# Rotary transfers on ScalarE's queue, and GpSimd's bias sums in the fourth step of a unit: an audio tower on eight cores

## The chip, the cores and the metric

One Trainium2 chip; the program runs on 8 of its cores, each on its own eighth of the batch, and no core talks to another. The time is the device time of the slowest core in microseconds (us). Each core has five engines that run their own instruction streams and meet only at semaphores: TensorE (PE; PEld is its weight load), VectorE (DVE), ScalarE (ACT), GpSimd (POOL) and SyncE (SP), which here only issues transfers. ScalarE can issue transfers too, from its own queue (SPq and ACTq in the rows).

## The reference

The input holds 128 sequences of 125 frames with 40 features. After the first stage each sequence has 121 tokens of 128 features.

```python
h = tok(x)                                # 5-frame convolution, relu, batch norm over all tokens
h = h + attn(layernorm(h))                # latent attention, 8 heads, causal, with rotary parts
h = h + ffn(layernorm(h))                 # 8 experts, all computed, the two best weighted per token

def attn(x):
    cq  = layernorm(x @ W_dq)  * q_g  + q_b
    ckv = layernorm(x @ W_dkv) * kv_g + kv_b
    q = concat(cq @ W_uq, rope(cq @ W_qr))      # 16 + 2 columns a head
    k = concat((ckv @ W_ukv)[:, :128], rope(x @ W_kr))
    ...                                         # softmax over earlier tokens, times v, times W_o

def expert(x):                                  # each of 8
    q, k, v = split(x @ Wqkv.T + bqkv)
    ctx = softmax(q @ k.T / 4) @ v @ Wo.T + bo
    x = layernorm(x + ctx) * g1 + be1
    h = gelu(gelu(x @ W1.T + bf1) @ W2.T + bf2)
    return layernorm(x + h) * g2 + be2
```

## The kernel before

Each core computes the statistics of the batch norm over all 128 sequences (the first 56 us), and then its own 16 sequences in four groups of four. A group passes nine attention units: unit 0 is the latent attention, units 1 to 8 are the experts' (expert e is unit e + 1). A unit has four steps, b = 0 to 3, one for each sequence. After the units come the eight feed-forward parts of the experts.

The program runs in turns. Turn q holds units 1 to 8 of group q, 32 steps, then the four steps of unit 0 of the next group n = q + 1, then the feed-forward parts of group q, beside which units 1 and 2 of the next group are prepared. The last turn has no next group (`ahead` is false). In the code of a turn a place is written (e, b): (6, 1) is the second step of expert 6, which is unit 7; (8, b) are the steps of the next group's unit 0.

Every engine has its own function `turn`, in which the order of its instructions is written out by hand; engines wait only on semaphores (`wait_ge`). TensorE in a step computes the scores of the step after it (`score_max`, L441, for the row maximum, which VectorE takes at L1093), its own scores again by key (`scores_by_key`, L458 and L468), and the weighted sums of the step before (`weigh`, L489), and then extra work by place (`more`): projections for the unit two ahead (L517), the output projection (L498), transposes of the normalized tokens (L504). ScalarE takes the exponentials in two halves (`exps`, L822), the reciprocals by logarithm and exponential (`reciprocals`, L832 and L835, after every second step), and extra work by place. VectorE's residual (L1267), normalization (`standardize`, L1082) and the sum into `acc` (L1300) lie between its row maxima.

Scores are computed from bfloat16 parts: q and k are split into three parts each (top, mid, low), and six pairs of parts are laid side by side in `q_stack` and `k_stack`, 96 rows. The parts are written by ScalarE (`top`, L848, and `mid`, L855) and by GpSimd (`low`, L307). SyncE copies them to their rows, twelve transfers a unit (`stack_up`, L349). There are two stacks; unit 0 and the odd units use the first. Unit 0 has twelve more rows for the rotary columns: VectorE computes them (`a_rotate`), ScalarE takes their top and mid parts (`r_tops` at (5, 3), `r_mids` at (6, 0)), GpSimd the low ones (`r_lows` at (6, 0)), and SyncE copies them in twelve transfers (`stack_rotary`, L362). In its turn SyncE issues `stack_up` for units 3 to 8, then `stack_rotary` for the next group, then `stack_up` for the next group's units 0, 1 and 2. `stack_up` first waits until the scores of the unit that used this stack last are done (`b_done`); for the next unit 0 this is unit 7. TensorE waits for all of these in the `score_max` of a unit's first step, which for the next unit 0 stands in place (7, 3).

GpSimd computes for each unit the sum of the tokens and the expert's output bias (`xbo`, L1445, four instructions), once the residual of the expert before has read the old sum. It also makes the `rest` and `low` parts and the reciprocal roots (L1391). Its loop over the steps has no wait of its own; a step is only a place in the order in which its instructions are written out.

Of the kernel before, what the change touches and what calls it, by code (L numbers as in the profile page):

```python
# [39 lines left out]
G = 4  # L40
# [3 lines left out]
E, F = 8, 512  # L44
# [3 lines left out]
ROPE = D // 8  # L48
# [13 lines left out]
HP = 32  # L62
# [27 lines left out]
def build_program(nc, args, x_dram, out):  # L90

    with ExitStack() as ctx:
# [224 lines left out]
        def _(sp):  # L317
# [59 lines left out]
            def turn(q, ahead):  # L377

                for unit in range(3, UNITS):
                    stack_up(q, unit)  # L380
                if ahead:
                    stack_rotary(q + 1)
                    for unit in range(3):
                        stack_up(q + 1, unit)
                if ahead:
                    sp.wait_ge(acc_done.sem, acc_done.at(q, E))
                    send(q, 0, G, out_sent.sem)
                else:

                    sp.wait_ge(half_done, 1)  # L390
                    send(q, 0, G // 2, half_sent)
                    sp.wait_ge(acc_done.sem, acc_done.at(q, E))
                    send(q, G // 2, G, out_sent.sem)
# [406 lines left out]
        def _(act):  # L800
# [62 lines left out]
            def r_mids(n):  # L863

                act.wait_ge(r_rest.sem, r_rest.at(n, 1))
                act.activation(r_part[1][0:2 * HP, :], rotary_left[0:2 * HP, :], ACT.Copy).then_inc(r_mid.sem, 1)
# [35 lines left out]
            def a_xT_out(n, i):  # L902

                act.wait_ge(z1T_done.sem, z1T_done.at(n, 1))
                act.activation(xT[:, :], bank(i), ACT.Copy).then_inc(xT_done.sem, 1)

            def first():

                for p in range(SETS):
                    act.wait_ge(s_bnst[p].sem, s_bnst[p].at(STAT_GROUPS // SETS, 0))  # L910
                act.wait_ge(zeroed, 1)
                act.wait_ge(mla_consts, 16 * len(MLA_CONSTS))
                exp_log_table()
                a_h_tok(0)
                a_x0T(0)
                a_latents(0)
                top(0, 0, 0, 5)
                top(0, 0, 1, 7)
                mid(0, 0, 0)
                mid(0, 0, 1)  # L920
                r_tops(0)
                r_mids(0)
                a_v_out(0)
                for b in range(G):
                    exps(0, 0, b, b)
                    if b:
                        reciprocals(0, 0, b - 1, b - 1)
                reciprocals(0, 0, G - 1, G - 1)
                a_xT_out(0, 5)
                top(0, 1, 0, 6)  # L930
                top(0, 1, 1, 7)
                v_evac(0, 0, 5)
                mid(0, 1, 0)
                mid(0, 1, 1)
                top(0, 2, 0, 4)
                mid(0, 2, 0)
                top(0, 2, 1, 6)
                mid(0, 2, 1)

            def turn(q, ahead):  # L940
# [16 lines left out]
                def more(e, b):  # L957
# [22 lines left out]
                        r_tops(n)  # L980
                    if ahead and (e, b) == (6, 0):
                        r_mids(n)
                    if ahead and (e, b) == (E - 1, 1):
                        a_v_out(n)

# [394 lines left out]
        def _(pool):  # L1380
# [36 lines left out]
            def turn(q, ahead):  # L1417
# [4 lines left out]
                def more(e, b):  # L1422
# [11 lines left out]
                        low(pool, *after, 0)  # L1434
                    if split and b == 2:
                        low(pool, *after, 1)
                    if e < E and b == 2:
                        if e == 0:

                            pool.wait_ge(z1_done.sem, z1_done.at(q, 1))  # L1440
                        if e == 0 and q == 0:
                            pool.wait_ge(bias_done, 1)
                        pool.wait_ge(res_done.sem, res_done.at(q, e))
                        for i in range(G):
                            ins = pool.tensor_tensor(tok(xbo, i), tok(x_tok, i), wslice("bo_rows", e)[0:T], ALU.add)  # L1445
                        ins.then_inc(xbo_done.sem, 1)
# [106 lines left out]
```

## Time and profile before

| what | value |
|---|---|
| time, median of three runs | 959.56 us (959.24 to 961.09) |
| the profiled execution | 966.19 us |
| its span, first to last instruction, core 2, the slowest | 964.4 us (cores: 950.1 to 964.4) |
| mean granted clock of TensorE, core 2 | 0.947 |
| TensorE busy | 869.9 us, 90% of the span |
| VectorE busy | 570.5 us, 59% |
| ScalarE busy | 527.6 us, 55% |
| GpSimd busy | 290.7 us, 30% |

Issuing a transfer isn't counted as busy. The granted clock is the share of TensorE's full clock that it was given. A row of a timeline shows start and duration, engine, line, operation, the tiles out and in, a count where several are merged, and in brackets the idle time of the engine before it with what ended it. The first turn's last two experts run from about 249 to 277 us on core 2.

### The profile page before, as it was taken

The numbers are of one execution on the slowest core, as the hardware profiler recorded it, in microseconds if no ns is written. First come the engines' busy times: TensorE is split into PE (matmuls) and PEld (weight loads), VectorE is DVE, ScalarE is ACT, GpSimd is POOL, SyncE is SP. The second block draws the span as 40 slices with busy tenths as digits, with TensorE's granted clock in tenths as the row PEclk, the third lists the DMA queues.
The fourth block names the chain that finished last, engine by engine and source line by source line (L and its number), as shares of the span: only waits on it lengthen the run. The fifth ranks groups of instructions, "written<-read, shape, count | busy, mean of one in ns | idle before, by whom it ended". The sixth has DMA issues, their size and how long they took to land.

```text
span 964.4 us, 25233 instructions; the slowest of 8 cores (950.1 to 964.4 us)
## 1 busy us (share of the span) xinstructions
PE 869.9 (90%) x9992; PEld 611.2 (63%) x9992; DVE 570.5 (59%) x1625; ACT 527.6 (55%) x958; POOL 290.7 (30%) x355
## 2 busy tenths in 40 slices
PE   6975667999999999999999998999999999897996
PEld 2432446778785558877865577878754677785443
DVE  2343324776754687776636778766456776564346
ACT  2432136667645566666555676666456666654432
POOL 0002013454510254453302444443113445431001
PEclk9985678999999999999999999999999999998887
DMA  5793104433220133433200333424002242420000
GB/s 120 181 284 131 39 25 107 120 93 97 73 63 1 29 96 84 116 86 104 72 2 13 86 93 86 111 66 114 21 0 63 73 116 75 120 69 1 1 0 11
DMA packets 70796, 73.36 MB, mean 76 GB/s; under 512 B 8199, under 2 KB 67607, under 8 KB 70423
## 3 DMA queue, kind: packets, MB, share of 16 engines
q1 hardware_dynamic: 70391, 71.61, 28.1%
q8 instruction: 80, 1.31, 0.6%
q14 instruction: 37, 0.30, 0.1%
q10 hardware_dynamic: 288, 0.14, 0.1%
HBM read 16.45 MB, written 0.99 MB: 18 GB/s over the span
## 4 chain that ended last, share of the span: by engine, by line
PE 70%; DVE 11%; SPq 8%; ACT 4%; issue 3%; DMA 2%; POOL 1%; POOLq 0%; DVEq 0%; ACTq 0%
PE psum L732 11%; PE psum L783 11%; PE psum L489 9%; PE psum L517 6%; PE psum L406 6%; PE psum L441 6%; SPq L349 5%; PE psum L458 5%; PE psum L468 5%; DVE z_tok L1082 4%; PE psum L498 3%; SPq L362 3%; DVE neg_max L1093 3%; PE psum L530 2%; PE psum L564 2%
## 5 line engine op out<-in xcount | busy, mean ns | idle before, releaser
L822 ACT ACTIVATE probs<-psum 121x484 f32<-121x484 f32 x288 | 151.7, 575 | 107.3 <-PE psum L468 106.6
L1093 DVE TENSOR_REDUCE neg_max<-psum 121x8 bf16<-121x968 f32 x144 | 167.4, 1162 | 52.6 <-PE psum L441 31.9
L1391 POOL TENSOR_TENSOR rstd<-veps,minus_half 121x4 f32<-121x4 f32 x64 | 64.7, 1011 | 306.7 <-DVE veps L1077 306.7
L1005 ACT ACTIVATE h1T<-psum,ecols 128x484 f32<-128x484 f32 x128 | 83.9, 664 | 96.5 <-PE psum L732 93.1
L783 PE MATMUL psum<-h1T,w 128*128 128x484 f32 x256 | 129.5, 594 | 0.0
L732 PE MATMUL psum<-x1T,w 128*128 128x484 f32 x256 | 129.3, 596 | 0.0
L441 PEld LDWEIGHTS psum<-k_stack,q_stack 96*121 96x121 bf16 (+1 forms) x1152 | 82.9, 139 | 58.0 <-issue 29.9
L441 PE MATMUL psum<-k_stack,q_stack 96*121 96x121 bf16 (+1 forms) x1152 | 92.6, 225 | 29.4 <-DVE neg_max L1093 14.3
L458 PE MATMUL psum<-q_stack,k_stack 96*121 96x121 bf16 (+1 forms) x1152 | 113.5, 222 | 0.0
L468 PE MATMUL psum<-ident_b,neg_max 121*121 121x121 bf16 x1152 | 112.7, 221 | 0.8 <-DVE neg_max L1093 0.8
L468 PEld LDWEIGHTS psum<-ident_b,neg_max 121*121 121x121 bf16 x1152 | 91.2, 137 | 3.5 <-DVE neg_max L1093 1.1
L458 PEld LDWEIGHTS psum<-q_stack,k_stack 96*121 96x121 bf16 (+1 forms) x1152 | 90.4, 138 | 3.5 <-issue 1.6
L489 PE MATMUL psum<-probs,v_one 121*32 121x121 f32 x2304 | 90.1, 274 | 0.5
L732 PEld LDWEIGHTS psum<-x1T,w 128*128 128x128 f32 x256 | 50.6, 199 | 57.8 <-issue 57.2
L489 PE MATMUL psum<-probs,ones 121*32 121x121 f32 x2304 | 86.3, 266 | 0.0
L299 POOL TENSOR_TENSOR q_left<-q_left,q_part 128x484 f32<-128x484 f32 x36 | 39.9, 1108 | 119.3 <-ACT q_part L848 119.3
L783 PEld LDWEIGHTS psum<-h1T,w 128*128 128x128 f32 x256 | 47.8, 198 | 43.3 <-issue 42.9
L1068 DVE BATCH_NORM_STATS2 st<-psum 121x6 f32<-121x128 f32 x128 | 28.5, 285 | 66.8 <-PE psum L512 66.8
L1082 DVE TENSOR_SCALAR z_tok<-s_tok,mv,rstd 121x128 f32<-121x128 f32 x128 | 67.0, 583 | 1.1 <-POOL rstd L1391 1.1
L1105 DVE TENSOR_TENSOR h1T<-psum,recip 128x242 f32<-128x242 f32 x64 | 26.2, 410 | 66.7 <-ACT recip L835 66.7
L406 PE MATMUL psum<-x1T,conv_w 80*128 80x484 f32 (+1 forms) x128 | 55.9, 599 | 9.5 <-DMA cols<-in_cols 9.5
L489 PEld LDWEIGHTS psum<-probs,ones 121*32 121x32 f32 x2304 | 63.8, 110 | 0.0
(141 smaller groups left out, 1338.2 us busy)
## 6 DMA issues: line engine op xcount, KB each, us to landing
q_stack<-q_part SPq DMA_DIRECT2D x216, 121.0 KB, 2.4
k_stack<-k_part SPq DMA_DIRECT2D x216, 121.0 KB, 2.4
x1T<-in_x SPq DMA_DIRECT2D x16, 468.8 KB, 4.7
w<-in_w SPq DMA_DIRECT2D x2, 2048.0 KB, 15.7
out<-acc SPq DMA_DIRECT2D x3, 242.0 KB
wo<-in_wo SPq DMA_DIRECT2D x1, 512.0 KB, 5.6
bo_rows<-in_bo_rows SPq DMA_DIRECT2D x1, 512.0 KB, 8.0
wq<-in_wq SPq DMA_DIRECT2D x1, 512.0 KB, 6.6
```

Source lines behind the costliest of these rows:

```text
L406: m = pe.matmul(bank(g % SETS), c_["conv_w"][0:n * D_IN, j * D:(j + 1) * D], x[0:n * D_IN, first_seq:first_seq + G, shift:shift + T], star ...
L441: m = pe.matmul(psum[0:T, h // HG, (h % HG) * T:(h % HG + 1) * T], head(q_stack[par], h, b, n), head(k_stack[par], h, b, n), start=h % HG ...
L458: pe.matmul(at[:, h * T:(h + 1) * T], head(k_stack[par], half * HG + h, b, n), head(q_stack[par], half * HG + h, b, n), start=h == 0, stop ...
L468: m = pe.matmul(at[:, h * T:(h + 1) * T], neg_max[b % 2][0:T, half * HG + h:half * HG + h + 1].to_broadcast([T, T]), ident_b[0:T, 0:T], st ...
L489: m = pe.matmul(psum[HP * j:HP * (j + 1), 7, col_at:col_at + T], of, probs[b % 2][0:T, h * T:(h + 1) * T], start=g == 0, stop=g == 1, skip ...
L732: pe.matmul(bank(c), const["w1"][:, e * F + c * D:e * F + (c + 1) * D], x1T[:, e * C:(e + 1) * C], start=True, stop=True).then_inc(up_done ...
L783: m = pe.matmul(bank(4 + e % 2), const["w2"][:, e * F + c * D:e * F + (c + 1) * D], h1T[:, c * C:(c + 1) * C], start=c == 0, stop=c == FC - 1)
L822: act.activation(probs[b % 2][0:T, half * C:(half + 1) * C], psum[0:T, 2 + half, 0:C], ACT.Exp, scale=MLA_SCALE if unit == 0 else EXP_SCAL ...
L1005: act.activation(h1T[:, c * C:(c + 1) * C], bank(c), ACT.Gelu, bias=ecol(f"bf1_{c}", e)).then_inc(gelu1_done.sem, 1)
L1082: ins = dve.tensor_scalar(dst, src, t_mv[0:T, 2 * i:2 * i + 1], t_rstd[0:T, i:i + 1], ALU.subtract, ALU.mult)
L1093: dve.tensor_reduce(neg_max[b % 2][0:T, :].rearrange("p (a h) -> p a h", a=2), psum[0:T, 0:2, 0:C].rearrange("p a (h k) -> p a h k", h=HG) ...
L1391: pool.tensor_tensor(dst[0:T, 0:m], src[0:T, 0:m], minus_half[0:T, 0:m], ALU.pow).then_inc(rstd_sig.sem, 1)
```

## The change

The transfers of the rotary rows inside the turns leave SyncE's stream: `stack_rotary` stays only in `first`, for the first group. ScalarE issues them instead, in parts (side 0 is q, side 1 is k): the top part of q, three transfers, at (6, 1); the top part of k, three, at (6, 2); the mid parts of both, two and two, at (6, 3); the low parts of both, one and one, at (7, 0). They stand at the end of these places of ScalarE's stream, behind its other work of the step and ahead of the next step's exponentials. Each part waits for its source and for the scores that last read those rows.

In GpSimd's stream the block that makes the bias sums is written out where b is 3 instead of 2.

```diff
@@ SyncE, turn @@
                 if ahead:
-                    stack_rotary(q + 1)
                     for unit in range(3):
                         stack_up(q + 1, unit)
@@ ScalarE, new function @@
+            def stack_rotary_part(n, side, part):
+
+                ready = (r_top, r_mid, r_low)[part]
+                act.wait_ge(ready.sem, ready.at(n, 1))
+                act.wait_ge(b_done.sem, b_done.at(n, -STEPS + G))
+                for i, pair in enumerate(PAIRS):
+                    if pair[side] == part:
+                        act.dma_start((q_stack, k_stack)[side][0][STACK + i:STACK_R:len(PAIRS), :],
+                                      r_part[part][side * HP:side * HP + ROPE, :]).then_inc(rotary_in.sem, 16)
@@ ScalarE, turn, more @@
                     if ahead and (e, b) == (6, 0):
                         r_mids(n)
+                    if ahead and e == 6 and b in (1, 2):
+                        stack_rotary_part(n, b - 1, 0)
+                    if ahead and (e, b) == (6, 3):
+                        stack_rotary_part(n, 0, 1)
+                        stack_rotary_part(n, 1, 1)
+                    if ahead and (e, b) == (7, 0):
+                        stack_rotary_part(n, 0, 2)
+                        stack_rotary_part(n, 1, 2)
@@ GpSimd, turn, more @@
                     if split and b == 2:
                         low(pool, *after, 1)
-                    if e < E and b == 2:
+                    if e < E and b == 3:
                         if e == 0:
                             pool.wait_ge(z1_done.sem, z1_done.at(q, 1))
                         ...
                     if ahead and (e, b) in ((0, 3), (2, 3), (3, 3)):
                         ahead_power(n, {0: 0, 2: 1, 3: 2}[e])
```

## Rows read from the trace of the kernel before

**Rows 1.** the page's part 4: the chain that ended last, by engine

```profile
PE 70%; DVE 11%; SPq 8%; ACT 4%; issue 3%; DMA 2%; POOL 1%; POOLq 0%; DVEq 0%; ACTq 0%
```

**Rows 2.** waits of TensorE on cores 2, 3, 4: us in total, times, longest

```profile
PE psum L441 <- DMA k_stack<-k_part: 3.3, 3, 1.9
...
PE psum L441 <- DMA k_stack<-k_part: 2.8, 4, 1.1
...
PE psum L441 <- DMA k_stack<-k_part: 5.1, 3, 2.3
```

**Rows 3.** timeline, TensorE, ends of three turns: start us, us, instructions, [idle before]

```profile
274.14 0.63 PE L441 MATMUL psum<-k_stack,q_stack 108*121 108x121 bf16 x8 [1.03 <-DMA k_stack<-k_part]
...
475.24 0.63 PE L441 MATMUL psum<-k_stack,q_stack 108*121 108x121 bf16 x8 [0.36 <-DMA k_stack<-k_part]
...
478.55 0.61 PE L441 MATMUL psum<-k_stack,q_stack 108*121 108x121 bf16 x8
...
677.80 0.64 PE L441 MATMUL psum<-k_stack,q_stack 108*121 108x121 bf16 x8 [1.86 <-DMA k_stack<-k_part]
...
682.68 0.61 PE L441 MATMUL psum<-k_stack,q_stack 108*121 108x121 bf16 x8
```

**Rows 4.** busy time by stretch, TensorE first; PEclk is the granted clock

```profile
677.80:682.70 4.90, 4.90 (x63) 4.23 (x64) 1.79 (x4) 1.15 (x2) 0.03 (x1) 0.65 0.01 3
```

**Rows 5.** timeline, SyncE's queue, end of the first turn

```profile
262.42 0.61 SPq L362 DMA_DIRECT2D q_stack<-r_part  x1
263.07 0.61 SPq L362 DMA_DIRECT2D k_stack<-r_part  x1
...
271.65 0.55 SPq L349 DMA_DIRECT2D k_stack<-k_part  x1
```

**Rows 6.** timeline, GpSimd, third step of unit 7, first turn

```profile
261.21 1.70 POOL L1445 TENSOR_TENSOR xbo<-x_tok,bo_rows 121x128 f32<-121x128 f32 x4
```

**Rows 7.** timeline, VectorE, the same stretch and after it

```profile
260.17 2.42 DVE L1082 TENSOR_SCALAR z_tok<-s_tok,mv,rstd 121x128 f32<-121x128 f32 x4
...
267.47 0.68 DVE L1300 TENSOR_TENSOR acc<-psum,h_tok 121x512 f32<-121x512 f32 x1
...
289.49 1.11 DVE L1082 TENSOR_SCALAR z_tok<-s_tok,mv,rstd 121x128 f32<-121x128 f32 x4
```

**Rows 8.** timeline, TensorE, the same stretch

```profile
260.39 0.39 PE L468 MATMUL psum<-ident_b,neg_max 121*121 121x121 bf16 x4
...
263.71 0.66 PE L441 MATMUL psum<-k_stack,q_stack 96*121 96x121 bf16 x8 [0.34 <-DVE neg_max L1093]
...
268.78 1.14 PE L498 MATMUL psum<-wo,h1T 128*121 128x128 f32 x8
```

**Rows 9.** transfers by line: ns min/median/max of the issue, first and last start

```profile
L362 SPq DMA_DIRECT2D q_stack<-r_part x24: 609/609/693, 101.0 to 665.7; - x24
...
L329 SPq DMA_DIRECT2D x1T<-in_x x16: 324/325/456, 0.7 to 55.6; - x16
...
L807 ACTq DMA_DIRECT2D conv_w<-in_conv_w x1: 412/412/412, 0.7 to 0.7; - x1
```

**Rows 10.** the page's part 5: ScalarE's exponentials, busy, mean ns of one

```profile
L822 ACT ACTIVATE probs<-psum 121x484 f32<-121x484 f32 x288 | 151.7, 575 | 107.3 <-PE psum L468 106.6
```

**Rows 11.** timeline, ScalarE, units 7 and 8, first turn

```profile
256.96 0.58 ACT L870 ACTIVATE v_one<-psum 121x512 f32<-121x512 f32 x1
257.57 1.04 ACT L822 ACTIVATE probs<-psum 121x484 f32<-121x484 f32 x2
...
263.41 0.75 ACT L948 ACTIVATE x1T<-psum,ecols 128x484 f32<-128x484 f32 x1 [1.95 <-PE psum L504]
264.92 1.04 ACT L822 ACTIVATE probs<-psum 121x484 f32<-121x484 f32 x2 [0.75 <-PE psum L468]
266.31 0.37 ACT L832 ACTIVATE log_sums<-psum 128x242 f32<-128x242 f32 x1 [0.35 <-PE psum L489]
```

**Rows 12.** timeline, SyncE's queue at the kernel's start

```profile
0.74 1.31 SPq L329 DMA_DIRECT2D x1T<-in_x  x3
```

## The prediction, made before the result was known

> **What bounds the kernel now.** I read the chain that ended last first, then the waits of TensorE, and then the timelines of all engines around the end of a turn. TensorE carries 70% of the chain; the next shares are VectorE's 11% and 8% of SyncE's queue [rows 1]. So the kernel is bound by TensorE, and another engine counts where TensorE waits for it. The change touches one such place: the step before the attention unit of the next group, three times in the kernel (the last turn has no group ahead). There TensorE waits for the stacked copies of q and k. On core 2, the slowest, the three waits make 3.3 us, on core 3, the second slowest, 2.8 (four waits), on core 4 5.1 [rows 2]. On core 2 they are 1.03, 0.36 and 1.86 us [rows 3]. After the longest, TensorE stands at a granted clock of 0.65 for 4.9 us [rows 4], a mixture of its two levels, 2.4 and 1.2 GHz: from this score_max to the next it takes 4.88 us (677.80 to 682.68), against 3.31 us (475.24 to 478.55) in the turn before, which had no fall [rows 3]. The fall cost 1.57 us.
>
> SyncE's queue shows why these waits exist. The last of the twelve rotary issues ends at 263.68, the next unit's twelve follow without a gap, and the last of these starts at 271.65 [rows 5]; with 2.4 us to landing, that is 274.1, where TensorE starts in [rows 3]. TensorE, though, had no work waiting for only 1.03 us: without the queue it would have started at 273.11.
>
> **Part 1, GpSimd.** The bias sums are generated in the fourth step instead of the third. A step of this loop is no wait, only a place in the order in which the instructions are written out. Behind the sums in the third step stands nothing, and ahead of them in the fourth nothing (the power for the group ahead comes after them in both). So GpSimd gets the same instructions in the same order, behind the same semaphores: 0 us, by reading. For the rival below I note what lies there: the four sums run from 261.21 to 262.91 [rows 6], beside four normalizing instructions of VectorE that take 2.42 us; four of them with GpSimd idle take 1.11 [rows 7].
>
> **Part 2, what it takes away.** Twelve issues by 0.65 us (0.609 each [rows 9] and about 0.04 between them), 7.8 us, leave SyncE's queue. They don't all come back: the twelve issues of the next unit's stack wait until the scores of the last step of unit 7 are done, at 260.39 + 0.39 = 260.78 [rows 8]. They then end at about 268.7 and land at 271.1, 2 us ahead of TensorE's 273.11. So the gain is all of the wait, and no more: on core 2 3.25 us, and 1.57 us if the clock stays up; together 4.8.
>
> **Part 2, what it adds.** ScalarE's queue issues 3, 3, 4 and 2 of these transfers, behind its work of the second, third and fourth step of unit 7 and the first of unit 8, and waits ahead of each part (two waits, about 0.06 us each by the gaps of SyncE's queue). Nothing new is waited for: the top and mid parts are ScalarE's own, and SyncE issued the low part at 262.42 [rows 5], straight behind the part before, where ScalarE asks after 269. What is paid is the time of ScalarE's sequencer, with the exponentials queued behind it, and behind these TensorE's weighted sums and the reciprocals on which VectorE's normalization waits. No trace shows a transfer of this kind issued by ScalarE. The nearest rows: the same kind on SyncE takes 0.609 us, one load from DRAM on ScalarE 0.412, loads on SyncE 0.325 when alone [rows 9]. The kind of the transfer sets it more than the engine, so I take 0.65 us with the gap; the low bound is 0.45. A second unknown is whether an issue runs while ScalarE's last instruction is still computing. Two exponentials of 575 ns [rows 10] take 1.04 us from the first's start to the second's end [rows 11], though a wait stands between them, so the sequencer works ahead; I take it that an issue starts when the instruction ahead of it has started, and keep "after its end" as the other bound.
>
> The sum for turn 0, step by step:
> - Second step: the value copy starts at 256.96; three issues and two waits make 2.07 us, so the next exponentials start at 259.03 instead of 257.57 [rows 11]: 1.46 us late. The reciprocals behind them are as late, then VectorE's normalization (from 260.17 [rows 7]) and its row maximum, for which TensorE already waits 0.34 us at 263.71 [rows 8]. That chain has no slack: TensorE is 1.46 us late here.
> - Third step: three issues end at about 263.4. The exponentials behind them are needed by 266.5. Nothing is lost; ScalarE idles 1.95 us there [rows 11].
> - Fourth step: x1T starts at 263.41 + 1.46 = 264.87; four issues and four waits, 2.84 us, end at 267.71. The exponentials would have started at 264.92 + 1.46 = 266.38, so they are 1.33 later still, and TensorE, which wants the first half at 268.13, gets it at 268.3: 0.2 us more.
> - First step of unit 8: the logarithm (266.31 [rows 11]) starts at 268.7, 2.4 late; acc, which ends at 268.15 [rows 7], ends at 270.5. The output projection, at 268.78 [rows 8], is due at 270.46: about 0.1 more. The last two issues end at 270.6 and land at about 273.0; they delay exponentials that TensorE wants later.
>
> Together TensorE is 1.8 us late when it comes to the next group's scores, at 274.9, and finds everything landed. Three turns cost 5.4 us. Core 2 pays 5.4 and gets back 4.8: +0.6 us. Core 3 gets back 2.8: +2.6. I take +1.1, nearer to core 2, which ended 3.4 us after core 3. The profiled execution took 966.19 us (span 964.4), 0.7% over the median of 959.56 of the runs shown; a difference of this size carries over as it is: 967.3 against that execution, 960.7 against the median.
>
> **Bounds.** Low: 0.45 us an issue with 0.04 between them, hidden as above. The second step is then 3 x 0.49 + 0.12 - 0.61 = 0.98 late and the later ones add nothing; the shifted normalization may lie less beside the sums of GpSimd, up to 0.33 us (the last of its four instructions, (2.42 - 1.11) / 4). Three turns cost 1.9 to 2.9, against 4.8: -1.9 to -2.9. High: 0.65 us, and nothing hidden. The second step is 2.07 late, x1T ends at 266.1, the exponentials start at 268.95, and acc ends 3.7 late at 271.8: the projection slips by 3.1. Three turns cost 9.2: +4.4.
>
> **The rivals.**
> 1. Issues are cheap on ScalarE (the low bound): 959.56 - 1.9 = 957.7, down to 956.6. For it speaks the 0.412 us row, against it that this is another kind of transfer.
> 2. Slower: ScalarE's issues hide behind nothing. 964.0. Place: the second step of unit 7, the exponentials at 257.57. It decides from 1.6 us a turn, where the cost passes 4.8.
> 3. TensorE's clock falls at the new wait. In the forecast it idles 1.5 us more ahead of 263.71; after 1.86 us in [rows 3] it fell, after 1.03 it didn't. Once in each turn, at 1.57, that adds 4.7: 965.4.
 If each issue waited for one of the other queue, four would take 5.4 us, x1T at 264.87 would release the exponentials at 270.3, acc would end at about 273, and the projection would slip by 4.4 us: 13.2 - 4.8 = +8.4, 968.0. The trace speaks against it: at the start SyncE's three issues took 1.31 us [rows 12] while ScalarE issued its two loads (the first 0.412 us from 0.7 [rows 9]); alone, three by 0.325 with gaps make 1.06. They slow each other by a quarter, and don't exclude each other.
> 5. Part 1 does move the sums away from the normalization. Then up to 28 units (seven in each of four turns) would gain up to 1.31 us, 37 us: 923. The order of the instructions speaks against it.
>
> The Trainium skill (Perfetto Trace Analysis, DMA Optimizations) advises to balance transfers over the issuing engines where one queue is solid with issues. The queue here is solid [rows 5], but by the sum above TensorE waits for it only 1 us a turn, and the other engine is not free.
>
> **How the numbers follow.** Forecast 0.48, rival 1 0.22, rival 2 0.15, rival 3 0.07, rival 4 0.05, rival 5 0.03. The predicted time is the forecast's, 960.7; its own range is 959.2 (core 2 with the 0.33 of each turn gained) to 962.2 (core 3). With both bounds and rival 3 the range is 956.6 to 965.6. About 0.2% (1.9 us) is what a measurement of this kernel can tell from no change. Faster: two thirds of rival 1, rival 5 and a little of the forecast, 0.22. Slower: rivals 2 to 4 and a quarter of the forecast, 0.38. The same: 0.40.
>
> **What would show it.** In the profile after, the wait of TensorE for k_stack should be gone in the three places, SyncE should pause between two stacks, and its next stack should start when the scores of unit 7 end. ScalarE should show 36 issues; their duration (0.6 or 0.45) and the start of the exponentials behind them (1.5 us late, 1 or 2) decide between forecast and rivals 1 and 2. TensorE's wait for neg_max ahead of the first step of unit 8 should be about 1.5 us longer. GpSimd's instructions should stand in the same order, the four normalizing instructions still take about 2.4 us. The forecast is wrong if ScalarE's issues shift no exponentials, if TensorE waits for the rotary rows themselves, or if the clock falls in each turn.

## The result, and the profile after

| | before | after |
|---|---|---|
| median | 959.42 us (958.58 to 962.44) | 964.63 us (960.97 to 967.76) |
| ratio, 95% interval | | 1.0049 [1.0033, 1.0065] |
| profiled execution | 966.19 us | 965.79 us |
| span of its slowest core | 964.4 us, core 2 | 962.9 us, core 3 |

The change makes the kernel slower, by 0.3 to 0.7%. The forecast was 960.7 us, with no change beyond 0.2% as the likeliest case; the measured 964.63 us lies inside the predicted range of 956.6 to 965.6. Two later comparisons of the same pair gave 1.0055 [1.0017, 1.0094] and 1.0023 [0.9962, 1.0083]. Executions in which the cores of one die took over 1% longer than those of the other, at a lower clock, are left out of all ratios and of the table in the last section.

By the page, SyncE's queue has left the chain and TensorE has taken its share. From the page of after, the chain that ended last by engine (before: [rows 1]):

```profile
PE 77%; DVE 10%; ACT 5%; issue 3%; DMA 2%; SPq 1%; POOL 1%; ACTq 1%; POOLq 0%; DVEq 0%
```

So the queue was relieved as meant. What was paid stands around the end of a turn, and the first one on core 3 is read here. Its times run 0.22 us ahead of those of core 2 in [rows 3] to [rows 11]: unit 0's query projection starts at 250.24 on core 2 before and at 250.02 here. "Late" below is the start after plus 0.22 minus the start before.

The issues themselves, all of the program; the columns are line, queue, tiles, count, and least, median and longest duration in ns:

```profile
L913 ACTq DMA_DIRECT2D q_stack<-r_part x18: 620/620/1117, 256.5 to 678.2; - x18
L913 ACTq DMA_DIRECT2D k_stack<-r_part x18: 620/620/646, 260.9 to 679.0; - x18
```

The timeline of ScalarE and its queue (start us, us, engine, line, operation, tiles, count, and in brackets the idle time before):

```profile
256.22 0.61 ACT L854 ACTIVATE q_part<-q_left 128x484 bf16<-128x484 f32 x1 [1.36 <-POOL q_left L299]
256.46 1.12 ACTq L913 DMA_DIRECT2D q_stack<-r_part  x1
256.73 0.58 ACT L869 ACTIVATE v_one<-psum 121x512 f32<-121x512 f32 x1
257.61 1.27 ACTq L913 DMA_DIRECT2D q_stack<-r_part  x2
258.99 1.04 ACT L821 ACTIVATE probs<-psum 121x484 f32<-121x484 f32 x2 [1.68 <-PE psum L488]
...
264.46 0.75 ACT L957 ACTIVATE x1T<-psum,ecols 128x484 f32<-128x484 f32 x1 [0.51 <-PE psum L503]
264.52 1.27 ACTq L913 DMA_DIRECT2D q_stack<-r_part  x2
265.89 1.27 ACTq L913 DMA_DIRECT2D k_stack<-r_part  x2
267.26 1.04 ACT L821 ACTIVATE probs<-psum 121x484 f32<-121x484 f32 x2 [2.04 <-PE psum L488]
268.18 0.38 ACT L831 ACTIVATE log_sums<-psum 128x242 f32<-128x242 f32 x1
```

An issue takes 0.62 us and the next starts 0.65 us after it. It runs beside the activation ahead of it: the first one starts at 256.46, before the value copy has started. What it delays is the activation behind it. The exponentials of the second step start 1.64 us late (258.99 + 0.22 - 257.57, [rows 11]), those of the fourth step 2.56, and the logarithm of unit 8's first step 2.09. The brackets name TensorE for these idle times, because the profile counts no issuing; TensorE had been done before. The 1.12 us of the first issue belong to the first turn: there the first one takes 1.12 to 1.26 us on every core, in the two later turns 0.65.

VectorE, same stretch:

```profile
261.25 0.41 DVE L1122 TENSOR_TENSOR h1T<-psum,recip 128x242 f32<-128x242 f32 x1 [2.37 <-ACT recip L834]
261.58 1.86 DVE L1099 TENSOR_SCALAR z_tok<-s_tok,mv,rstd 121x128 f32<-121x128 f32 x4
263.36 1.15 DVE L1110 TENSOR_REDUCE neg_max<-psum 121x8 bf16<-121x968 f32 x1
...
269.03 0.41 DVE L1122 TENSOR_TENSOR h1T<-psum,recip 128x242 f32<-128x242 f32 x1 [2.60 <-ACT recip L834]
269.36 0.68 DVE L1317 TENSOR_TENSOR acc<-psum,h_tok 121x512 f32<-121x512 f32 x1
```

TensorE, same stretch:

```profile
250.02 1.08 PE L516 MATMUL psum<-y,mla_uq 64*128 64x484 f32 x2
...
261.76 0.62 PE L488 MATMUL psum<-probs,v_one 121*32 121x121 f32 x16 [1.03 <-issue]
...
264.57 0.66 PE L440 MATMUL psum<-k_stack,q_stack 96*121 96x121 bf16 x8
...
267.88 0.43 PE L457 MATMUL psum<-q_stack,k_stack 96*121 96x121 bf16 x4 [0.20 <-ACT probs L821]
...
269.70 0.62 PE L488 MATMUL psum<-probs,v_one 121*32 121x121 f32 x16 [0.69 <-DVE h1T L1122]
...
270.67 1.13 PE L497 MATMUL psum<-wo,h1T 128*121 128x128 f32 x8
...
275.34 0.63 PE L440 MATMUL psum<-k_stack,q_stack 108*121 108x121 bf16 x8 [0.35 <-DVE neg_max L1110]
```

TensorE stops in three new places: 1.03, 0.20 and 0.69 us. It is 1.08 us late at the row-maximum scores of 264.57 ([rows 8]: 263.71) and 2.11 at the output projection of 270.67 ([rows 8]: 268.78). At the next group's scores the wait for `k_stack` of 1.03 us [rows 3] has become one of 0.35 us for the row maximum: 0.68 us came back, and 275.34 is 1.42 late.

SyncE's queue, same stretch:

```profile
254.46 0.55 SPq L349 DMA_DIRECT2D k_stack<-k_part  x1
260.87 1.80 SPq L349 DMA_DIRECT2D q_stack<-q_part  x3
262.77 3.44 SPq L349 DMA_DIRECT2D k_stack<-k_part  x3
...
269.49 0.62 SPq L349 DMA_DIRECT2D k_stack<-k_part  x1
```

It pauses from 255.01 to 260.87, as forecast, and starts when the scores of unit 7 end. Its twelve issues end at 270.11, which with the offset is 1.6 us after the 268.7 of the forecast; the one long issue in the row of 3.44 us makes this difference (the three of the row ahead of it take 1.80, and 3.44 - 1.80 = 1.64). Nothing waits for it.

To compare kernels, one stage is taken from the timeline of TensorE: from the start of unit 0's query projection (250.02 above) to the first feed-forward matmul behind it (293.43), for each of eight cores and three turns. "To L580" ends at the first matmul of unit 0's values (`mla_uv`), right behind the output projection; "to scores" at the next group's row-maximum scores (275.34 above). Medians, and for the whole stage the mean, in us:

| kernel | to L580 | to scores | whole stage, mean (least to most) | three turns |
|---|---|---|---|---|
| before | 19.51 | 23.97 | 42.46 (41.26 to 44.84) | 127.4 |
| after | 21.69 | 25.40 | 43.67 (43.22 to 45.24) | 131.0 |
| e1_sums_only | 19.51 | 23.41 | 42.10 (41.25 to 46.30) | 126.3 |
| e2_no_rotary_transfers | 19.51 | 23.22 | 41.28 (41.25 to 41.33) | 123.8 |
| e3_second_step_three | 20.59 | 24.29 | 42.58 (41.86 to 45.03) | 127.7 |
| e4_third_step_three | 19.51 | 23.21 | 41.28 (41.25 to 41.42) | 123.8 |
| e7_late_six | 20.41 | 24.12 | 42.44 (42.13 to 44.38) | 127.3 |
| e6_issues_twice | 21.62 | 25.33 | 43.55 (43.22 to 44.77) | 130.6 |
| e5, e9, e10 (idle gaps) | 19.51 | 23.22 | 41.28 (41.25 to 41.33) | 123.8 |
| e8, e11 (the change again) | 21.62 | 25.33 | 43.54 (43.21 to 45.09) | 130.6 |

Before the change, a turn that doesn't wait for a transfer needs 23.21 us to the scores and 41.28 for the whole stage; this is the floor. The change removes what lies above the floor, 1.2 us a turn on the mean, and adds 2.4 on the mean (2.2 to L580 by the medians). The profile of e1, whose turns are those of before, has 42.10 in place of 42.46, so the part above the floor is 0.8 to 1.2 us a turn.

### The profile page after: what moved, and what is told of

It is laid out like the page before. It is cut to its first block, busy times and chain, and to the rows that moved or that the text cites. A ratio compares the mean times of both kernels' runs of the same rounds, so it can differ in the third digit from the quotient of the medians.

```text
span 962.9 us, 25239 instructions; the slowest of 8 cores (954.6 to 962.9 us)
## 1 busy us (share of the span) xinstructions
PE 868.0 (90%) x9992; PEld 612.1 (64%) x9992; DVE 570.0 (59%) x1625; ACT 526.8 (55%) x958; POOL 290.2 (30%) x355
## 4 chain that ended last, share of the span: by engine, by line
PE 77%; DVE 10%; ACT 5%; issue 3%; DMA 2%; SPq 1%; POOL 1%; ACTq 1%; POOLq 0%; DVEq 0%
PE psum L731 11%; PE psum L488 11%; PE psum L782 11%; PE psum L516 7%; PE psum L440 7%; PE psum L457 5%; PE psum L467 5%; PE psum L405 5%; PE psum L497 4%; DVE z_tok L1099 4%; DVE neg_max L1110 3%; PE psum L529 3%; PE psum L563 2%; ACT probs L821 2%; PE psum L511 2%
## 5 line engine op out<-in xcount | busy, mean ns | idle before, releaser
L731 PE MATMUL psum<-x1T,w 128*128 128x484 f32 x256 | 126.9, 586 | 0.0
L782 PE MATMUL psum<-h1T,w 128*128 128x484 f32 x256 | 126.1, 580 | 0.0
L1099 DVE TENSOR_SCALAR z_tok<-s_tok,mv,rstd 121x128 f32<-121x128 f32 x128 | 65.0, 567 | 1.1 <-POOL rstd L1408 1.1
```

Of the source, the lines that this page charges most:

```text
L731: pe.matmul(bank(c), const["w1"][:, e * F + c * D:e * F + (c + 1) * D], x1T[:, e * C:(e + 1) * C], start=True, stop=True).then_inc(up_done ...
L782: m = pe.matmul(bank(4 + e % 2), const["w2"][:, e * F + c * D:e * F + (c + 1) * D], h1T[:, c * C:(c + 1) * C], start=c == 0, stop=c == FC - 1)
L1099: ins = dve.tensor_scalar(dst, src, t_mv[0:T, 2 * i:2 * i + 1], t_rstd[0:T, i:i + 1], ALU.subtract, ALU.mult)
```

## The experiments

Ratios are to runs of the kernel before on the same chip, with the 95% interval.

**The bias sums alone.** The change without its part for ScalarE:

```diff
-                    if e < E and b == 2:
+                    if e < E and b == 3:
```

> Part 1 of the change alone: the bias sums are written out in the fourth step. Theory A (a step is no wait, so GpSimd's stream is the same): 959.4 us, ratio 1.000, GpSimd's sums still directly behind the low part of k, the four normalizing instructions beside them still about 2.4 us. Theory B (the sums do move, away from or towards other work): the sums start some 3 us later in each unit and the time moves by over 0.2%, down to 923 us where the normalization gets its 1.3 us a unit back, or up by the 5 us of the whole change.

Measured: 1.0001 [0.9966, 1.0037]. The order on GpSimd is that of [rows 6], the four sums directly behind the `low` parts. Its timeline (core 3; L1445 are the sums):

```profile
261.44 1.10 POOL L307 TENSOR_TENSOR k_part<-k_left,k_part 128x484 bf16<-128x484 f32 x1
262.50 1.68 POOL L1445 TENSOR_TENSOR xbo<-x_tok,bo_rows 121x128 f32<-121x128 f32 x4
```

A step of this stream without a wait between it and the next moves nothing. Part 1 is nothing, and rival 5 is out.

**No rotary transfers in the turns at all**, neither on SyncE nor on ScalarE:

```diff
@@ SyncE, turn @@
-                    stack_rotary(q + 1)
@@ TensorE, score_max @@
-                        pe.wait_ge(rotary_in.sem, rotary_in.at(q, rotary_in.n))
+                        pe.wait_ge(rotary_in.sem, rotary_in.at(0, rotary_in.n))
@@ ScalarE, r_tops @@
-                act.wait_ge(rotary_in.sem, rotary_in.at(n, 0))
+                act.wait_ge(rotary_in.sem, rotary_in.at(min(n, 1), 0))
```

> The relief alone: in the turns nobody issues the rotary transfers (12 of them, in each of three turns), so unit 0 of groups 1 to 3 scores with the rotary rows of group 0; SyncE's queue is as in the changed kernel, ScalarE's as in the kernel before. Theory A (the queue delays TensorE by its wait for k_stack less the 0.35 us that it would wait for the row maximum anyway): the scores of unit 0 start 23.2 us after the projection of its q on every core and in every turn (before: 23.2 to 25.3), the feed-forward part 41.3 us after it (before: 42.5 on the mean of cores and turns), so 3.5 us less in all, ratio 0.9965 (0.995 to 0.998). My recorded sum would give 4.8 us on core 2, ratio 0.995. Theory B (the queue is hidden, or the earlier transfers cost something themselves): ratio 1.000 or more.

Measured: 1.001 [0.998, 1.0041], and the stage at the floor in all 24 turns. This is all that relieving SyncE can give: 127.4 - 123.8 = 3.6 us in three turns, 2.5 counted from the 126.3 of e1. Why the ratio doesn't show it is taken up in the last section.

**Three issues in one step.** Of the twelve, only the top part of q goes to ScalarE, in the second step (e3), or only the top part of k, in the third (e4). SyncE keeps the other nine: `stack_rotary` gets a list of the parts that it leaves out. ScalarE's `stack_rotary_part` is that of the change. What e4 has instead stands behind the #.

```diff
@@ SyncE, turn @@
-                    stack_rotary(q + 1)
+                    stack_rotary(q + 1, ((0, 0),))      # e4: ((1, 0),)
@@ ScalarE, turn, more @@
                     if ahead and (e, b) == (6, 0):
                         r_mids(n)
+                    if ahead and (e, b) == (6, 1):      # e4: (6, 2)
+                        stack_rotary_part(n, 0, 0)      # e4: (n, 1, 0)
```

> Of the twelve transfers ScalarE issues three, q's top part, in the second step of unit 7; SyncE the other nine. GpSimd's sums as before. Theory A (the place counts: the exponentials, the reciprocals, the normalization and the row maximum of the first step of unit 8 are late by 1.1 to 1.6 us, and nothing is left of SyncE's lateness): the output projection of unit 8 is 1.1 us later than before, the feed-forward part starts 42.4 us after the projection of unit 0's q (42.5 before), ratio 1.000 (0.9985 to 1.0015). Theory B (each issue costs its twelfth of the 2.1 us by which the whole change is late): 0.5 us later, 41.8, ratio 0.998.

> Of the twelve transfers ScalarE issues three, k's top part, in the third step of unit 7; SyncE the other nine. GpSimd's sums as before. Theory A (ScalarE idles 1.95 us behind the exponentials that this delays, and nobody waits for them): TensorE loses nothing, SyncE ends 2 us earlier, the feed-forward part starts 41.3 to 41.6 us after the projection of unit 0's q (42.5 before), ratio 0.9965 (0.995 to 0.998). Theory B (each issue costs the same wherever it stands): as for the three in the second step.

Measured: e3 0.9985 [0.994, 1.0029], stage 42.58, to L580 20.59 (+1.08); e4 0.9989 [0.9952, 1.0026], stage 41.28, to L580 19.51. Three issues cost TensorE time in the one place and nothing in the other. The median of 1.08 us hides three cases: 1.1 to 1.5 in the first turn, whose first issue takes 1.12 to 1.46 us; 0.6 to 0.8 in the two others; and 2.1 to 3.8 in six of the 24 turns, in which TensorE's granted clock falls to 0.50 behind the new stop. ScalarE in e3 and then in e4, core 3:

```profile
255.75 1.12 ACTq L916 DMA_DIRECT2D q_stack<-r_part  x1
256.03 0.58 ACT L872 ACTIVATE v_one<-psum 121x512 f32<-121x512 f32 x1
256.90 1.27 ACTq L916 DMA_DIRECT2D q_stack<-r_part  x2
258.28 1.04 ACT L824 ACTIVATE probs<-psum 121x484 f32<-121x484 f32 x2 [1.67 <-PE psum L491]
```

```profile
258.12 1.10 ACTq L916 DMA_DIRECT2D k_stack<-r_part  x1
258.33 0.55 ACT L986 ACTIVATE x0T<-psum 8x484 f32<-8x484 f32 x1
259.25 1.27 ACTq L916 DMA_DIRECT2D k_stack<-r_part  x2
260.63 1.04 ACT L824 ACTIVATE probs<-psum 121x484 f32<-121x484 f32 x2 [1.75 <-PE psum L491]
262.03 0.75 ACT L960 ACTIVATE x1T<-psum,ecols 128x484 f32<-128x484 f32 x1 [0.36 <-PE psum L506]
```

In e4 the exponentials are late too, but behind them ScalarE still idles 0.36 us ahead of `x1T`; before, it idled 1.95 there [rows 11]. And e4 shows that the wait for the stacks needs only three issues less: taken by 0.65, they bring the twelve behind them forward by 1.95 us, and of the waits of before the longest lay 2.07 above the floor.

**The late six alone**: the mid parts at (6, 3), the low parts at (7, 0), the top parts left to SyncE. The edit is that of e3 with these parts and places.

> Of the twelve transfers ScalarE issues the last six (mid and low parts) in the fourth step of unit 7 and the first of unit 8, as in the changed kernel; SyncE the six top ones. GpSimd's sums as before. Theory A (two chains, one from the second step by normalization and row maximum, one from the fourth by exponentials, logarithm and acc): the second alone costs 0.8 us at the output projection of unit 8 (20.3 us after the projection of unit 0's q, against 19.5 before and 21.6 in the changed kernel), the feed-forward part at 42.1. Theory B (lateness comes from the second step alone, the fourth only inherits it): 19.5 and 41.3.

Measured: 1.0021 [0.9991, 1.0051], stage 42.44, to L580 20.41. TensorE in e7, core 3:

```profile
266.72 0.43 PE L460 MATMUL psum<-q_stack,k_stack 96*121 96x121 bf16 x4 [0.51 <-ACT probs L824]
268.54 0.62 PE L491 MATMUL psum<-probs,v_one 121*32 121x121 f32 x16 [0.69 <-DVE h1T L1123]
```

Even without the delay of the second step, the late chain stops TensorE twice, for 1.2 us together. So the late issues don't only add a little to the delay of the second step: alone they cost 0.9 us a turn.

**Every issue twice**: the changed kernel, with SyncE's `stack_rotary` kept; ScalarE's copies go to unused rows of the stacks and count on a semaphore of their own, `scrap_in` (two waits for it are left out here).

```diff
@@ SyncE, turn @@
+                    stack_rotary(q + 1)
                     for unit in range(3):
                         stack_up(q + 1, unit)
@@ stack_rotary_part @@
-                        act.dma_start((q_stack, k_stack)[side][0][STACK + i:STACK_R:len(PAIRS), :],
-                                      r_part[part][side * HP:side * HP + ROPE, :]).then_inc(rotary_in.sem, 16)
+                        act.dma_start((q_stack, k_stack)[side][0][STACK_R + i:STACK_R + 2 * len(PAIRS):len(PAIRS), :],
+                                      r_part[part][side * HP:side * HP + ROPE, :]).then_inc(scrap_in.sem, 16)
```

> The twelve transfers are issued twice in each turn: by SyncE as in the kernel before, and by ScalarE, in the places of the changed kernel, to twelve rows of the stacks that nobody reads. Theory A (ScalarE's lateness covers SyncE's queue whole, so that taking the issues off SyncE is worth nothing in the changed kernel): the output projection of unit 8 21.6 us and the feed-forward part 43.4 to 43.8 us after the projection of unit 0's q, as in the changed kernel; ratio to the kernel before as there, 1.003 to 1.006. Theory B (the relief pays in the changed kernel too): 1.2 us later in each turn than there, 44.9, ratio 1.007 to 1.009.

**The change itself**, beside it on the same chip.

> The changed kernel itself, beside the kernel before on the chip of the next three. Theory A: on cores whose clock stays up the span is 5 us longer than before (957.5 against 952.5), of which the three turns' ends explain 3.6 us (43.67 against 42.46 us from the projection of unit 0's q to the feed-forward part, on the mean) and falls of TensorE's clock elsewhere the rest; ratio 1.002 to 1.007. Theory B (the 0.5% of the first result was a matter of that chip): ratio within 0.998 to 1.002 and equal spans.

Measured: e6 1.0055 [1.0019, 1.009], e8 1.0055 [1.0017, 1.0094]; stages 43.55 and 43.52. SyncE's relief is worth nothing once ScalarE has issued: in e6 TensorE comes to the scores so late that the full queue has nearly always landed by then. In three of 24 turns TensorE still waits for it, 0.38 to 0.46 us, where 0.35 are the floor. One of them (TensorE, core 3 of e6, for comparison with the last row of TensorE above):

```profile
276.51 0.63 PE L442 MATMUL psum<-k_stack,q_stack 108*121 108x121 bf16 x8 [0.41 <-DMA k_stack<-k_part]
```

**Five issues in ScalarE's idle gaps**: the top part of k ahead of `x1T` in the fourth step, where ScalarE idles 1.95 us [rows 11], and the low parts ahead of unit 0's value copy at (7, 1), where it idles too. SyncE keeps seven.

```diff
@@ SyncE, turn @@
-                    stack_rotary(q + 1)
+                    stack_rotary(q + 1, ((1, 0), (0, 2), (1, 2)))
@@ ScalarE, turn, more @@
+                    if ahead and (e, b) == (6, 3):
+                        stack_rotary_part(n, 1, 0)
                     if b == 3 and e > 0:
                         x1_out(e - 1)
...
                     if ahead and (e, b) == (E - 1, 1):
+                        stack_rotary_part(n, 0, 2)
+                        stack_rotary_part(n, 1, 2)
                         a_v_out(n)
```

> A version for speed: ScalarE issues five of the twelve transfers where it idles, k's top part behind the exponentials of unit 7's fourth step ahead of x1T, the two low ones behind the exponentials of unit 8's second step ahead of the value copy; SyncE the other seven. GpSimd's sums as before. Theory A (issues in idle time cost nothing): the feed-forward part 41.3 us after the projection of unit 0's q on every core and in every turn; the span of cores whose clock stays up 950.3 us, 2.4 less than before; ratio 0.996 to 0.999. Theory B (an issue delays ScalarE wherever it stands): 41.8 or more, no gain.

> The version with five transfers issued where ScalarE idles, once more, for the interval: its first comparison left the sign of its gain open, 0.9988 (0.9954 to 1.0022), since the slowest core's clock moved by more than the gain. Theory A (1.2 us a turn from SyncE's queue): the mean span over cores 2 to 4 us under the kernel before, ratio 0.996 to 0.999. Theory B (what the turns gain is given back where TensorE's clock falls, in the feed-forward parts): equal mean spans, ratio 0.999 to 1.001.

> The kernel of e5_idle_gaps: five of the twelve rotary transfers on ScalarE, placed where it idles, the others on SyncE. The question is the time alone: e5 and e9 gave 0.9988 and 0.9967 with intervals that touch 1. My theory: no turn loses time in a wait for the stacks or on ScalarE's path, so the mean core is some 2 to 3 us shorter than before's and the ratio is 0.997 to 0.999; the slowest core shows less of it than the mean core, because a core's last feed-forward part is about 10 us longer where its clock stays low. Rival: what the turns gain is lost in the feed-forward parts on every core, mean core as before, ratio 1.000 to 1.002.

> The changed kernel itself, beside e10 on the same chip, to compare the two directly. Each turn ahead of a group loses about 2.2 us on every core on ScalarE's path (the step from unit 0's q projection to the first feed-forward matmul 43.4 to 43.7 us against 41.3 in e10). Three turns: a mean core 6 to 7 us longer than e10's, ratio to before 1.004 to 1.006. Rival: the clock sets the difference, then the stage differs by less than 1 us a turn or the mean cores by more than 10 us.

Measured: e5 0.9988 [0.9954, 1.0022], e9 0.9967 [0.9927, 1.0006], e10 0.9964 [0.992, 1.0009]; weighted by the inverse squares of their intervals, 0.9975 [0.9953, 0.9998]. The stage is at the floor in all 72 turns. The mean core span fell by 2.6, 1.9 and 2.0 us (e10: 952.6 against 954.6). Beside e10, the change itself gave 1.0023 [0.9962, 1.0083] in e11, with a mean core of 958.6, 6.0 us over e10's; the turns alone would make 130.7 - 123.8 = 6.9. ScalarE in e5, core 3:

```profile
258.46 1.19 ACTq L916 DMA_DIRECT2D k_stack<-r_part  x1
258.49 0.57 ACT L824 ACTIVATE probs<-psum 121x484 f32<-121x484 f32 x1
259.68 1.27 ACTq L916 DMA_DIRECT2D k_stack<-r_part  x2
261.00 0.75 ACT L960 ACTIVATE x1T<-psum,ecols 128x484 f32<-128x484 f32 x1 [1.95 <-PE psum L506]
```

The idle time ahead of `x1T` is the 1.95 us of before, with three issues inside it. This is the version to use of those tried. It is better than the changed kernel by about 0.7%, and than the one before by 0.02 to 0.5%, all three comparisons taken together. None of them alone excludes no change, and the second and third were run because the one before had left the sign open, so the pooled interval is weaker evidence than its width says. Nor do the runs tell e5 from e4, whose turns are at the floor too with three issues moved.

## Where the prediction held and where it failed

The direction held, and the range held by luck (see the sum below). The size did not: +1.1 us was forecast and +5.2 measured.

**Part 1** was right: 0 us (e1).

**The price of an issue** was right: 0.65 us was taken from SyncE's rows [rows 9], and 0.62 with a pitch of 0.65 was measured, but for the first issue of the first turn; the low bound of 0.45, with rival 1, falls. That an issue runs beside the activation ahead of it was right too, and rival 2 falls as a mechanism. Its time, 964.0, is nearest to what came, but from other terms.

**The relief was too large.** The prediction put it so: "the gain is all of the wait, and no more: on core 2 3.25 us". Under each of these waits lies one for the row maximum, 0.35 us, which had been hidden; it stands in the last row of TensorE above, and without any transfer (e2) it is still there. A wait with two conditions gives back only the distance to the second. To the scores, core 2 took 23.90, 23.23 and 24.73 us before, against the floor of 23.21: 0.69 + 0.02 + 1.52 = 2.2 us come back, not 3.25. The fall of the clock was right (1.57 by [rows 3]; the stage of that turn lay 44.34 - 41.28 = 3.06 over the floor, 1.54 more than the wait). So core 2 gets back 3.8 where 4.8 was counted.

**The cost of the second step was too large, the cost of the late steps too small.** The exponentials of the second step came 1.64 late where 1.46 was forecast, since the first issue took 1.12 instead of 0.62 (and started 0.28 us sooner than counted). But the shifted normalization took 1.86 instead of the 2.42 of [rows 7], 0.56 less where the low bound allowed for 0.33; TensorE's scores were 1.08 late, not 1.46. The forecast put the 2.42 down to GpSimd's sums, and the traces show something else. GpSimd and the first of the four normalizing instructions, before (core 2) and then after (core 3):

```profile
260.15 1.10 POOL L307 TENSOR_TENSOR k_part<-k_left,k_part 128x484 bf16<-128x484 f32 x1
260.17 1.17 DVE L1082 TENSOR_SCALAR z_tok<-s_tok,mv,rstd 121x128 f32<-121x128 f32 x1
...
260.60 1.10 POOL L307 TENSOR_TENSOR k_part<-k_left,k_part 128x484 bf16<-128x484 f32 x1 [0.62 <-ACT k_part L854]
261.58 0.62 DVE L1099 TENSOR_SCALAR z_tok<-s_tok,mv,rstd 121x128 f32<-121x128 f32 x1
261.65 1.70 POOL L1462 TENSOR_TENSOR xbo<-x_tok,bo_rows 121x128 f32<-121x128 f32 x4
```

The first instruction took 1.17 us beside GpSimd's `low` part of k, and 0.62 where it lay beside it for its first 0.12 us only. The three behind it took 0.49 to 0.50 each in both kernels, beside the sums both times. So the time won lies in the first instruction, which the delay moved away from the `low` part; the sums lie beside the others in both kernels. Whether `low` itself is the cause was not tried apart.

The step that failed outright is "The output projection, at 268.78 [rows 8], is due at 270.46: about 0.1 more": the fourth step and the first of unit 8 were to add 0.3 us together, and they added 1.03 (2.11 - 1.08). I followed the delay from the reciprocals to `acc`, behind which the projection had 0.63 us of slack (268.15 to 268.78). But `weigh`, L489 before, waits in every even step for VectorE's product with the reciprocals of the two steps before (`norm_done`, L480; not the normalization of [rows 7]). From the timeline of the kernel before, core 2, this product and then TensorE's weighted sums:

```profile
267.15 0.41 DVE L1105 TENSOR_TENSOR h1T<-psum,recip 128x242 f32<-128x242 f32 x1 [1.57 <-ACT recip L835]
...
267.81 0.62 PE L489 MATMUL psum<-probs,v_one 121*32 121x121 f32 x16
```

The matmuls start 0.25 us behind the product's end (267.56) before, and 0.26 us behind it (269.44 to 269.70) after. No slack was there to take anything up: the logarithm is 2.09 us late, the product 2.10, the matmuls 2.11. By the code and the times the same wait stops TensorE at 261.76, where the product ends at 261.66; in all 24 turns the matmuls of this place start 0.10 us behind it. The wait that was forecast to grow, the one for the row maximum at 263.71, shows no idle time any more, because TensorE already arrives late; the scores still start 0.06 us behind the row maximum's end (264.51 to 264.57).

**The sum.** A turn costs 2.1 to 2.2 us to L580 instead of 1.8, and gives back less. That 1.8 came so near was luck: the second step was counted 0.4 us too dear and the late steps 0.7 too cheap. Core 2's three stages grew from 127.6 to 130.3, +2.7, where +0.6 was forecast; core 3's from 125.4 to 130.2, +4.8 instead of +2.6; the mean core's by 3.6. "Nearer to core 2" was a choice between these two, and the mean core is between them. The mean core spans of e8 and e11 lie 5.3 and 4.0 us over those of before. The 3.6 rests on one profile of before; counted from e1's 126.3 the change adds 4.7. So the turns explain 3.6 to 4.7 of the 5.2 between the medians. That the measured time lies inside the range is luck as well: the forecast itself said +1.1, and the range reached so high by a fall of the clock in every turn (rival 3) and by issues that hide behind nothing (the high bound), and neither is what happened. For the stated upper end, 965.6, the prediction gives no sum; its highest term inside the range is rival 3's 965.4.

**The other rivals.** The clock (rival 3) fell, though not in each turn. In the turn that was read above it stayed up, and behind the scores it falls in none of the changed kernel's turns: from there to the first feed-forward matmul that turn takes 293.43 - 275.34 = 18.09 us, and a turn of before without a fall 41.28 - 23.21 = 18.07. But ahead of L580 TensorE's granted clock goes to 0.50 in 8 of the 24 turns after (4 of 24 each in e8 and e11), behind one of the new stops (0.6 to 1.0 us). TensorE on core 4, second turn, by stretch (us, busy time, granted clock, DMA share, GB/s), the stop and then the fall:

```profile
463.31:465.31 2.00, 0.97 (x26) 1.00 0.03 6
467.31:473.31 6.00, 6.00 (x70) 0.50 0.74 198
```

Before, no clock falls there; it falls behind the scores in 5 of 24 turns, where TensorE had waited 1.9 to 2.4 us. The sixteen turns after without a fall take 21.62 us to L580 on the mean, all 24 take 21.89: the falls cost 0.27 us a turn, 0.8 in three, where rival 3 counted 4.7. The forecast itself had counted none.

The queues don't exclude each other (rival 4): four issues of ScalarE ran at 264.52 to 267.16 at their full pace, while SyncE issued; two of them fell inside one long issue of SyncE (263.36 to 265.58). The 3.44 us row of SyncE holds a long issue, but such issues are there without ScalarE too; L349 on core 3 of the kernel before (ns: least, median, longest):

```profile
L349 SPq DMA_DIRECT2D k_stack<-k_part x216: 546/583/2185, 92.0 to 855.4; - x108
```

By the Trainium skill (Perfetto Trace Analysis, DMA Instruction — HWDGE) an issue locks the block that generates descriptors. An exclusion of one queue by the other is not seen in this trace: a pitch of 0.65 us on ScalarE with SyncE's queue busy is the pitch SyncE has by itself in [rows 5].

The Trainium skill (Perfetto Trace Analysis, DMA Optimizations) says that balancing transfers over the engines that can issue them may help where issuing is the bottleneck. It paid in the turns of e5 and not in those of the change: what counted was how many issues were moved, five and not twelve, and where they stand in ScalarE's order.

## What to carry to other kernels

A transfer issued from ScalarE cost its sequencer the whole issue time here (0.62 us), and the instruction behind it paid. Put such an issue ahead of an instruction that waits for something else anyway, and move only as many as the wait needs. When a delay is followed through a kernel, look up all waits of each consumer in the code, not only the one that the timeline shows: the one with no slack carries the delay (here TensorE started 0.25 us behind its producer in both kernels). And a wait's length is not what its removal gives: subtract the wait that lies under it, read from a core or a turn that never had the first.

## What had not been expected

Gains in the turns do not all reach the slowest core. In some executions the last feed-forward part runs at a lower clock on one or more pairs of neighbouring cores. From the profile of before, TensorE by stretch (us, busy time, granted clock, DMA share, GB/s), core 5 and then core 2:

```profile
900.00:910.00 10.00, 10.00 (x29) 1.00 0.00 0
...
900.00:910.00 10.00, 10.00 (x24) 0.81 0.00 0
```

From the first matmul of that part to the end, cores 2 and 3 take 76.5 and 76.3 us, the others 65.9 to 67.5. In the profile of e1 it is cores 0 and 1 (77.5 and 76.6), in that of e11 cores 2 and 3 again (76.5 and 76.7), in that of e2 three pairs (76.1 to 77.3), in that of e9 none (65.9 to 66.9). TensorE is busy throughout in both cases, so no wait explains these 10 us.

The spans of the executions, taken by pairs of cores and parted at a mean clock of 0.954, show what the turns did and what the pairs did (mean span of a pair in us, number of pairs):

| kernel | clock 0.954 and over | below | before, same chip |
|---|---|---|---|
| e2_no_rotary_transfers | 950.4 (15) | 960.6 (25) | 952.6 (84), 962.5 (32) |
| e4_third_step_three | 950.3 (22) | 960.3 (18) | the same as e2 |
| e3_second_step_three | 954.0 (35) | 964.1 (5) | the same as e2 |
| e5_idle_gaps | 955.7 (13) | 960.5 (31) | 957.4 (28), 962.9 (96) |
| e6_issues_twice | 960.6 (12) | 967.8 (28) | the same as e5 |
| e7_late_six | 958.1 (10) | 964.8 (34) | the same as e5 |
| e8_changed_again | 961.2 (10) | 969.2 (26) | the same as e5 |
| e9_idle_gaps_again | 950.3 (30) | 960.0 (6) | 952.8 (61), 962.6 (7) |
| e10_idle_gaps_five | 949.8 (21) | 961.0 (7) | 952.6 (43), 964.1 (9) |
| e11_changed_five | 957.3 (21) | 967.7 (3) | 952.6 (43), 964.1 (9) |

Within the upper class each kernel moves about as its turns do. Counted from the profile of before and then from that of e1, the turns of e2, e4, e5, e9 and e10 gained 3.6 or 2.5 us, and their pairs gained 1.7 to 2.8; those of e3 lost 0.3 or 1.4 (pairs 1.4), those of the changed kernel in e11 3.3 or 4.4 (pairs 4.7), in e8 3.2 or 4.3 (pairs 3.8). But one pair below the bound sets the time of all eight cores. In e2 25 of 40 pairs were below it and in e4 18 of 40, against 32 of 116 before; this hides their gain in the ratios of 1.001 and 0.9989. What puts a pair there, and whether shorter turns do it more often, stays open: e9 and e10, whose turns are as short, show 13 of 64 against 16 of 120 before on their chips, and e5 31 of 44 against 96 of 124. It wasn't tried apart.
